# Cross-attention with folded weights: both weight folds in unsplit fp32, A folded first and W2 after the scores

**Trace summary.** One profiled execution on the slowest core, in us unless ns is written; L12 is line 12 of the kernel. 1 busy time (PEld: TensorE's weight loads), 2 busy tenths in 40 slices (PEclk: granted clock), 3 DMA queues, 4 the chain that ended last, 5 costly groups with the idle time before them and its releaser, 6 DMA issues.

```text
span 89.1 us, 1224 instructions; the slowest of 8 cores (87.3 to 89.1 us)
## 1 busy us (share of the span) xinstructions
PE 71.4 (80%) x395; PEld 63.0 (71%) x395; DVE 69.8 (78%) x156; ACT 49.8 (56%) x87; POOL 54.4 (61%) x60
## 2 busy tenths in 40 slices
PE   3949958998495998999999991394964999969980
PEld 3937627797584976899998890393953999769970
DVE  0037998996999699999966902999999999999560
ACT  5062249328966799494932899796682883220000
POOL 3008169998499999999899206699966039500000
PEclk9999999999999999999999999999999569999999
DMA  0979999999999999956700000000000000000342
GB/s 6 196 239 309 274 255 226 285 229 314 418 332 312 292 323 285 315 139 159 264 11 0 0 0 0 0 0 0 0 0 0 0 7 0 0 0 0 135 186 91
DMA packets 3574, 12.49 MB, mean 140 GB/s; under 512 B 528, under 2 KB 1168, under 8 KB 2928
## 3 DMA queue, kind: packets, MB, share of 16 engines
q1 hardware_dynamic: 3568, 12.41, 47.2%
HBM read 11.50 MB, written 0.92 MB: 139 GB/s over the span
## 4 chain that ended last, share of the span: by engine, by line
DVE 30%; PE 18%; DMA 16%; POOL 13%; ACT 9%; SPq 6%; issue 6%; POOLq 0%
DMA wq<-in_wq 16%; DVE prob L871 7%; PE ps L342 4%; ACT z L650 4%; DVE c_lo L749 4%; PE ps L344 4%; POOL z_rstd L1050 4%; PE ps L343 4%; PE ps L486 3%; DVE xt_lo L749 3%; POOL xw L1102 3%; POOL wq_lo L1023 2%; DVE a_lo L749 2%; DVE c_hi L894 2%; POOL rt_lo L1057 2%
## 5 line engine op out<-in xcount | busy, mean ns | idle before, releaser
L1063 POOL TENSOR_TENSOR z_lo<-z,z_hi 128x768 fp32r<-128x768 f32 x6 | 12.7, 2132 | 6.1 <-ACT z_hi L659 6.1
L502 PE MATMUL ps<-pt,z_hi 128*128 128x448 f32 x30 | 11.0, 405 | 0.0
L499 PE MATMUL ps<-pt,z_lo 128*128 128x224 f32 x36 | 9.5, 293 | 1.2 <-POOL z_lo L1063 1.2
L1018 POOL TENSOR_TENSOR wvd_lo<-wvd,wvd_hi 128x384 fp32r<-128x384 f32 x4 | 4.6, 1150 | 8.0 <-ACT wvd_hi L579 8.0
L499 PEld LDWEIGHTS ps<-pt,z_lo 128*128 128x128 f32 x36 | 7.7, 214 | 1.9 <-issue 1.2
L342 PE MATMUL ps<-rt_lo,g_hi 128*112 128x376 f32 x24 | 8.3, 347 | 0.1
L343 PE MATMUL ps<-rt_hi,g_lo 128*112 128x376 f32 x24 | 8.0, 334 | 0.0
L344 PE MATMUL ps<-rt_hi,g_hi 128*112 128x376 f32 x24 | 8.0, 334 | 0.0
L342 PE MATMUL ps<-wk_lo,wq_hi 128*128 128x386 f32 x16 | 5.6, 348 | 2.5 <-POOL wk_lo L1035 2.5
L486 PE MATMUL ps<-ident,prob 112*128 112x112 f32 x24 | 3.1, 276 | 5.5 <-DVE prob L871 5.5
L1068 POOL TENSOR_TENSOR w_lo<-w,w_hi 128x512 fp32r<-128x512 f32 x3 | 4.1, 1395 | 4.5 <-ACT w_hi L602 4.5
(11 more groups left out here) (118 smaller groups left out, 231.9 us busy)
## 6 DMA issues: line engine op xcount, KB each, us to landing
z<-in_ctx SPq DMA_DIRECT2D x2, 1152.0 KB, 20.7
raw_t<-in_ctx_cols SPq DMA_DIRECT2D x2, 1126.5 KB, 23.3
wvd<-in_wvd SPq DMA_DIRECT2D x4, 448.0 KB, 7.4
wq<-in_wq SPq DMA_DIRECT2D x4, 256.0 KB, 13.0
wd_rows<-in_wd_rows SPq DMA_DIRECT2D x1, 1024.0 KB, 22.1
x<-in_x SPq DMA_DIRECT2D x2, 448.0 KB, 13.8
x_cols<-in_x_cols SPq DMA_DIRECT2D x1, 896.0 KB, 5.3
wk<-in_wk SPq DMA_DIRECT2D x2, 384.0 KB, 10.2
```

Of the source, the lines that this page charges most:

```text
L499: last = nc.tensor.matmul(c_bank(b, k)[:, 0:N], z_lo[b][:, j, cols], pt[b][:, j, 0, :], start=False, stop=False)
L502: last = nc.tensor.matmul(c_bank(b, k), z_hi[b][:, j, cols], hi_lo, start=False, stop=j == MT - 1)
L1063: nc.gpsimd.tensor_tensor(z_lo[b][:, js, :], z[b][:, js, :], z_hi[b][:, js, :].bitcast(F32), ALU.subtract).then_inc(z_split[b], 1)
```

**Old kernel.**

- median of 3 runs: 92.74 us (92.72 to 92.97)
- the profiled execution: 90.92 us, span 89.1 us on the slowest core
- spans of the cores: 87.3 to 89.1 us
- TensorE matmuls busy: 71.4 us, 80%
- VectorE busy: 69.8 us, 78%
- GpSimd busy: 54.4 us, 61%
- ScalarE busy: 49.8 us, 56%
- chain that ended last: VectorE 30%, TensorE 18%, DMA 16%, GpSimd 13%, ScalarE 9%

**Computes.**

```python
qn  = layer_norm(x, g_q, be_q)            # x   (16, 224, 512)
kvn = layer_norm(ctx, g_kv, be_kv)        # ctx (16, 750, 384)
q = einsum('bnq,eq->bne', qn, Wq) + bq    # Wq (512, 512)
k = einsum('bmk,ek->bme', kvn, Wk) + bk   # Wk (512, 384)
v = einsum('bmk,ek->bme', kvn, Wv) + bv   # Wv (512, 384)
attn = softmax(einsum('bne,bme->bnm', q, k))
hidden = einsum('bne,fe->bnf', einsum('bnm,bme->bne', attn, v), Wd) + bd
return x + hidden                         # all fp32
```

**Change tried.** W2 and A are each multiplied with one fp32 matmul per tile in place of three fp32r ones; their hi and lo copies are gone, and centring wk is now written in place. wvd is loaded last. The A fold comes first on TensorE; the W2 fold is cut into three by k and stands between the scores and the first context product. Scaling x^T goes from ScalarE to VectorE and its hi copies to ScalarE, two hi copies of the raw context go to GpSimd, the second batch's statistics stand later on VectorE, the orders on ScalarE and GpSimd and the PSUM banks follow, and the SBUF layout changes. The core of the diff:

```diff
-WK = KD + 2
+WK = KD + 1
-W2_BANK0 = 0
+W2_BANKS = [7, 4, 4]
 @@ loads
-            load_wvd(0)
-            load_wvd(1)
             load_wk(0)
-            load_wvd(2)
-            load_wvd(3)
             load_wq(0)
             load_x(0)
             load_wq(1)
+            load_x(1)
             load_wk(1)
             load_wq(2)
-            load_x(1)
             load_wq(3)
             for b in range(PB):
+                sp.dma_start(raw_t[b][:], ctx_cols_in[b]).then_inc(ctx_t_loaded[b], 16)
                 sp.dma_start(z[b][:], ctx_in[b]).then_inc(ctx_loaded[b], 16)
-                sp.dma_start(raw_t[b][:], ctx_cols_in[b]).then_inc(ctx_t_loaded[b], 16)
-            sp.wait_ge(w2_filled, KC)
+            for e in range(EC):
+                load_wvd(e)
 @@ TensorE
-            def fold_w2(e):
-                def part(l, r, start, done):
-                    for k in range(KC):
-                        last = nc.tensor.matmul(ps[:, W2_BANK0 + k, :], l[:, e, k * P:(k + 1) * P], r[:, e, KD:],
-                                                start=start, stop=done)
...
-                part(wvd_hi, wvd_hi, e == 0, False)
-                part(wvd_hi, wvd_lo, False, False)
-                part(wvd_lo, wvd_hi, False, e == EC - 1)
+            def fold_w2(k):
+                if k == 0:
+                    pe.wait_ge(smax_ready, 2)
+                elif k == 2:
+                    pe.wait_ge(w2_ready, 2)
+                for e in range(EC):
+                    if k == 0:
+                        pe.wait_ge(wvd_loaded[e], 16)
+                    last = nc.tensor.matmul(ps[:, W2_BANKS[k], :], wvd[:, e, k * P:(k + 1) * P], wvd[:, e, KD:],
+                                            start=e == 0, stop=e == EC - 1)
+                last.then_inc(w2_filled, 1)
             def fold_a(e):
-                pe.wait_ge(wq_hi_ready, e + 1)
-                pe.wait_ge(wq_split, e + 1)
-                pe.wait_ge(wk_split, e + 1)
-                pe.wait_ge(ck_split, e + 1)
+                pe.wait_ge(wk_ready, e + 1)
+                pe.wait_ge(wq_loaded[e], 16)
+                pe.wait_ge(ck_ready, e + 1)
                 for qc in range(QC):
-                    last = product(ps[:, A_BANK0 + qc, 0:WK], wq_hi[:, e, cols], wq_lo[:, e, cols], wk_hi[:, e, :],
-                                   wk_lo[:, e, :], e == 0, e == EC - 1)
+                    last = nc.tensor.matmul(ps[:, A_BANK0 + qc, 0:WK], wq[:, e, qc * P:(qc + 1) * P], wkg[:, e, :],
+                                            start=e == 0, stop=e == EC - 1)
 @@ TensorE, order
-            for e in range(EC):
-                fold_w2(e)
-            for e in range(EC - 1):
-                fold_a(e)
-            for b in range(PB):
-                transpose_x(b)
-            fold_a(EC - 1)
+            fold_a(0)
+            fold_a(1)
+            transpose_x(0)
+            fold_a(2)
+            transpose_x(1)
+            fold_a(3)
...
+            score_tile(2)
+            score_tile(3)
+            fold_w2(0)
             spread_rows(1, 0)
-            score_part(2, 0)
             spread_rows(1, 1)
...
+            fold_w2(1)
             for f in range(PF):
                 transpose_p(0, f)
-            score_part(3, 2)
+            fold_w2(2)
             context(0, 0)
 @@ ScalarE, order
+            exp_tile(0)
+            normalise_z(0, range(0, 2))
+            exp_tile(1)
             hi_z(0, 0)
+            normalise_z(0, range(2, MT))
             hi_z(0, 1)
             hi_z(0, 2)
+            take_rows(1)
+            take_w2(0)
+            exp_tile(2)
+            exp_tile(3)
+            take_w2(1)
             for f in range(PF):
                 hi_pt(0, f)
+            take_w2(2)
+            normalise_z(1, range(4, MT))
+            for i in range(ZP):
+                hi_z(1, i)
 @@ VectorE, order
+            scale_xt(0)
...
             divide(0)
+            z_stats_of(1, range(MT))
+            z_variance(1)
             divide(1)
             normalise_z(1, range(4))
-            for f in range(PF):
-                lo_pt(0, f)
             max_tile(2)
             bias_tile(2)
             max_tile(3)
             bias_tile(3)
+            dot_c2(0)
+            dot_c2(1)
+            for f in range(PF):
+                lo_pt(0, f)
 @@ GpSimd, order
+            sum_ca(2)
+            sum_ca(3)
+            hi_rt(0, 1)
+            hi_rt(0, 2)
             lo_rt(0, 1)
-            rstd_z(0)
             lo_rt(0, 2)
...
-            rstd_z(1)
+            rstd_z(0)
             lo_rt(1, 1)
             pool.wait_ge(g_filled, KC)
             for b in range(PB):
                 last = nc.gpsimd.memset(prob[b][:, :, M:], 0.0)
             last.then_inc(prob_padded, 1)
+            rstd_z(1)
```

More of the change, by code:

```diff
@@ L47 @@
 NV = sum(n for _, n in VECTORS.values())
-W2_BANK0 = 0
+W2_BANKS = [7, 4, 4]
 A_BANK0 = 3
+CA_BANK = 7
 XT_BANKS = [0, 1, 2, 7]
 G_BANK0 = 0
-SMALL_BANK = 7
-T_BANK = 3
-K_ROW_BANKS = [3, 4]
+T_BANK = 1
+K_ROW_BANKS = [1, 2]
 ROW_PIECES = [(0, 4), (4, MT)]
-ROW_PLACES = [[(3, 0), (7, 256)], [(2, 0), (2, 0)]]
+ROW_BANKS = [[3, 2], [5, 6]]
 S_BANKS = [4, 6, 0, 2]
-PT_BANKS = [[4, 5, 6], [0, 1, 2]]
+PT_BANKS = [5, 6, 7]
 PF = MT // 2
-C_BANKS = [[7, 4, 5], [3, 6, 0]]
-H_BANKS = [1, 2, 7, 4, 3]
+C_BANKS = [[0, 1, 4], [2, 3, 5]]
+H_BANKS = [0, 1, 6, 7, 4]
 OUT_PIECES = [(f, 0, NB) for f in range(EC - 1)] + [(EC - 1, b * N, (b + 1) * N) for b in range(PB)]
@@ L115, in program @@
             rt_hi.append(sb(f"rt_hi{b}", [P, KC, M + 1], F32R))
+        z_hi = [sb(f"z_hi{b}", [P, MT, KD], F32R) for b in range(PB)]
+        rows = [sb(f"rows{b}", [NR, M]) for b in range(PB)]
         w2_hi = sb("w2_hi", [P, KC, E], F32R)
@@ L119, in program @@
         w2_lo = sb("w2_lo", [P, KC, E], F32R)
+        wvd = sb("wvd", [P, EC, KD + E])
+        wd_rows = sb("wd_rows", [P, EC, E])
+        g_hi, g_lo = (sb(n, [P, KC, NB], F32R) for n in ("g_hi", "g_lo"))
+        with ExitStack() as once:
+            wq, wk = sb("wq", [P, EC, QD], on=once), sb("wk", [P, EC, KD], on=once)
+            wkg = sb("wkg", [P, EC, WK], on=once)
+        pt = [sb(f"pt{b}", [P, MT, 2, N], F32R) for b in range(PB)]
+        with ExitStack() as once:
+            cw = sb("cw", [P, PB, KC, N], on=once)
+            c_hi, c_lo = (sb(n, [P, KC, NB], F32R, on=once) for n in ("c_hi", "c_lo"))
@@ L120, in program @@
+        xw = sb("xw", [P, QC, NB])
+        xt_hi, xt_lo = (sb(n, [P, QC, NB], F32R) for n in ("xt_hi", "xt_lo"))
+        with ExitStack() as once:
+            prob = [sb(f"prob{b}", [NR, NT, MP], on=once) for b in range(PB)]
         a_hi, a_lo = (sb(n, [P, QC, KD], F32R) for n in ("a_hi", "a_lo"))
         with ExitStack() as once:
[L124 to L137, removed]
-            for b in range(PB):
[L139 to L142, removed]
@@ L237, in program @@
         rt_hi_ready = sem("rt_hi_ready")
+        rt_hi_pool = sem("rt_hi_pool")
         rt_split = sem("rt_split")
@@ L267, in row_place @@
         def row_place(b, i):
[L268 to L273, removed]
+            j0, j1 = ROW_PIECES[i]
+            return ps[0:NR, ROW_BANKS[b][i], 0:(j1 - j0) * P]
         def rt_split_of(b, k):
@@ L279, in rt_split_of, with rt_hi_of @@
             return rt_split, RT_DVE.index((b, k)) + 1
-        def xt_hi_of(qc):
-            return (xt_hi_dve, qc + 1) if qc < XT_DVE else (xt_hi_act, qc - XT_DVE + 1)
+        def rt_hi_of(b, k):
+            if (b, k) in RT_HI_POOL:
+                return rt_hi_pool, RT_HI_POOL.index((b, k)) + 1
+            return rt_hi_ready, RT_HI_ACT.index((b, k)) + 1
         def c_bank(b, k):
             return ps[:, C_BANKS[b][k], 0:2 * N]
-        WD_DVE = 2
-        XT_DVE = 2
+        RT_HI_POOL = [(0, 1), (0, 2)]
+        RT_HI_ACT = [(0, 0), (1, 0), (1, 1), (1, 2)]
         RT_POOL = [(0, 1), (0, 2), (1, 1)]
@@ L387, in transpose_x @@
                 pe.wait_ge(ident_ready, 2)
+                if b == 0:
+                    pe.wait_ge(k_rows_ready, 2)
                 if b < PB - 1:
@@ L406, in fold_ca @@
                 for k in range(KC):
-                    last = nc.tensor.matmul(ps[:, SMALL_BANK, k:k + 1], ca_acc[:, k * P:(k + 1) * P], ones[:], start=True,
+                    last = nc.tensor.matmul(ps[:, CA_BANK, k:k + 1], ca_acc[:, k * P:(k + 1) * P], ones[:], start=True,
                                             stop=True)
@@ L440, in spread_rows @@
                     pe.wait_ge(u_ready, 1)
-                    pe.wait_ge(ca_ready, 1)
-                elif i == 1:
-                    pe.wait_ge(rows_ready, 2 * b + 1)
+                    pe.wait_ge(g_split, KC)
+                else:
+                    pe.wait_ge(smax_ready, NT)
                 for j in range(j0, j1):
@@ L453, in score_part @@
                 n0 = i * NR
-                if i == PB * NT - 1 and k == 0:
+                if i == 1 and k == 0:
+                    pe.wait_ge(ca_ready, 1)
+                if i == NT and k == 0:
```

(128 more changed lines are left out.)

153 lines of the change are left out of this document (28 added, 125 removed).

**Effect.** The kernel now needs 7.3% more time.

| | before | changed |
|---|---|---|
| median of 4 runs each, side by side | 92.85 us (92.72 to 93.27) | 98.31 us (97.43 to 99.04) |
| ratio | | 1.0734, 95% interval 1.0576 to 1.0892 |
| profiled execution, span of the slowest core | 90.92 us, 89.1 us | 98.72 us, 96.6 us |
| spans of the cores | 87.3 to 89.1 us | 92.4 to 96.6 us |

The change made the kernel slower, by 7% as the ratio has it; 85.4 us were forecast. Beside other experiments, on another chip, the changed kernel gave 1.0755 (1.0526 to 1.0984).

A forecast was written before the change was run, and what follows sets the result against it. Up to A, loads were taken as the bound (last wq piece at 20.3 us). Span 89.1 - 7.3 = 81.8 us, plus 3.6 to measured time, gave 85.4 us, range 82.2 to 88.8.

The forecast's parts named there:

- Loads no longer hold A: Start of TensorE's work: with wvd loaded last, A starts near 8.3 us and ends near 21, 8.5 us earlier.
- The price of unsplit fp32, 1.76 ns a column: Both folds on TensorE: at the warm-up's price per column, A and W2 take 10.8 us each.
- Statistics of the first batch (z_rstd) near 33 us, scores done near 44: Between A and W2: z_rstd of batch 0 comes near 33 us, against 37.7 before; scores end near 44.
- The other side, 96 us: W2 and batch 1's softmax run serially, lower clock behind gaps, folds at twice the price: adds some 11 us; slower 0.05.
- W2, the spreads and the transposes take 13 us to the first context product: Between scores and context: 13 us, W2 partly filling idle softmax slices; first context product near 57.5 us against 60.9.
- A stall of the second context product, some 2 us: Context: z's split begins on ScalarE after W2 is taken, stalling the second context some 2 us; it ends near 71.
- 10.3 us from the start of hidden to the end: Kernel's end: hidden starts near 71.5 us instead of 78.8, with the 10.3 us from there to the end as before.
- 3.6 us between span and measured time: Added after the last stage: 3.6 us on the forecast span of 81.8 us, giving 85.4 us measured time.

The follow-up runs named there:

- the version without gaps: Changed kernel with filler transposes, second batch's z normalised later and the end's order undone: 90.35 us in one execution, 97.35 to 98.76 in four others.

**Why the prediction was wrong.**

The kernel took 98.31 us against 92.85 (medians; ratio 1.0734), where 85.4 us were forecast. The main cause is the new order, not the fp32 products: W2's fold, which used to run while the loads of wq and wk came in, now stands between the scores and the first context product, where its products take 10.9 us of TensorE, and 12.0 us lie between these two stages that used to touch. Ahead of it the scores ended only 3.2 us earlier than before, behind it the context took 5.0 us less, and the end 3.6 us more: 7.5 us of span are lost on the slowest core. The new order has three losses on top of W2's place: lower clock behind new gaps, waits on VectorE beside GpSimd ahead of the second batch's softmax, and the order at the end. With fillers that keep TensorE busy in the gaps, the normalising moved behind GpSimd's parts and the end undone, and W2 left where the change puts it, one execution took 90.35 us beside 90.72 and 91.22 for the kernel before. There G starts 5.6 us earlier than before, the stretch from G to the last score is 3.4 us shorter and the context 4.9 us; the 11.9 us of W2's place and 1.0 us more ahead of hidden take nearly all of that back. The plan itself is worth little or nothing, and the losses are what made it slower.

- **Loads no longer hold A: right.** A started at 8.7 us (8.3 forecast), then never waited for a load, and its last product ended 7.3 us earlier than before (23.7 against 31.0). Of 8.5 us forecast, 1.6 came from a wrong reading: 29.4 us, taken for the end of A before, is the end of one of its products on the chain; the last ended at 31.0.
- **The price of unsplit fp32, 1.76 ns a column: right while TensorE has its full clock.** W2's 12 products took 10.9 us (10.8 forecast). A product of 385 columns takes 0.65 us against 0.176 for one fp32r pass, so an unsplit product costs more than the three passes it replaces. The Trainium skill, "FP8 and Floating Point Precision", TensorE Precision Notes, says that true fp32 takes four passes through the array; by these rows it costs 3.7.
- **Statistics of the first batch (z_rstd) near 33 us, scores done near 44: this is the step that failed.** z_rstd came at 41.1 us and the scores ended at 56.4, and these 12.4 us are most of the 14.8 by which the span was missed. The forecast gave the stretch from the end of A (21) to the last score 23 us, without saying of what, and let G follow A at once and TensorE keep its clock. A ended 2.7 us later than forecast, for lower clock in its first half. Then G waited 4.4 us for its operands, the hi copies of A behind those of x^T: a term put at nothing. G and the scores took 28.3 us instead of 23, 3.1 of the excess by lower clock; in the kernel before, without its wait of 3.4 us for the softmax and the transposes behind it, they took 24.3. With the fillers the scores still ended at 50.5 us, 6.5 later than forecast: A 1.9, the wait 2.3, G and the scores with fillers in them 2.3.
- **Part of the wait ahead of G is VectorE beside GpSimd.** On four of the eight cores VectorE's second lo part of x^T took 1.5 us beside GpSimd's lo parts of the raw context, and G waited 3.0 to 4.4 us; on the others it took 0.6 us and G waited 1.8 to 2.4.
- **The clock: kept out of the sum, and named by the sentence on the other side.** The new order left TensorE with gaps of 3.4, 4.4, 1.3 and 2.9 us, and at each TensorE ran 3.4 us or more at the lower clock (granted 0.50). That cost, on the slowest core, 2.9 us in A and 1.6 each in G, the scores and hidden, from the spacing of the matmuls. With 72 idle transposes in the four gaps the ratio to the kernel before fell from 1.07 to 1.042. That gain is not the clock's alone: the fillers also moved VectorE's and GpSimd's work apart, which by the traces gave 2.1 us ahead of G. The Trainium skill, "TensorE: Matmul & The Clock Gate", HAM oscillation, describes this return to 1.2 GHz behind idle stretches; the trace agrees, with 0.50 at the gap of 3.43 us, and after 1.29 us as well.
- **The other side, 96 us: nearest to the 98.31 measured, and given only a small chance.** It had the lower clock behind gaps, which is seen, and W2 and the second batch's softmax one after the other, which is seen in part: they lie beside each other, and the later of the two counts.
- **W2, the spreads and the transposes take 13 us to the first context product: right in size (12.0 us), wrong in what it hides.** Behind it lay a second chain of nearly the same length: VectorE normalises the second batch's z in 6.14 us, then come its maxima and exponentials, and only then does ScalarE take W2's second third, which frees the bank for the last third. With three quarters of W2 left out the kernel still took 96.6 to 99.0 us; TensorE just waited 5.3 us for that copy. Of two nearly equal limits, taking one away gives little.
- **Why the normalising took 6.14 us.** Three of the four instructions ran 1.96 to 1.98 us, as long as GpSimd's lo part of z beside them (1.92 to 1.96 us), the fourth 0.48; moved behind GpSimd's parts the four took 1.64 us together. In the kernel before they took 1.65 us beside such a part, and there GpSimd's took 3.67 us instead of 1.8: either engine can be the one that pays. The Trainium skill, "SBUF — State Buffer", SBUF: two separate sides, says that VectorE in a two-port mode and GpSimd hold one pair of ports in turn, for whole instructions; the two durations agree.
- **A stall of the second context product, some 2 us: wrong, but the whole was right.** The stall was 0.16 us; the context took 13.4 us from first to last, as forecast (57.5 to 71). The first context product of the kernel before, put at 60.9 us, had started at 59.5.
- **10.3 us from the start of hidden to the end: too short by 1.6,** all of it the lower clock. And hidden began 2.9 us after the context, not 0.5 us: with ScalarE's hi copies of W2 behind the scaling of the first batch's context again, and VectorE's last two dot products behind the second batch's, the wait fell to 1.6 us.
- **3.6 us between span and measured time: a mismatch.** It set the span of one execution against the median of others; within one execution it was 1.8 us before and is 2.1 us now. With 1.8 the forecast would have been 83.6 us, farther off.
- **Unsplit folds alone, in the old order,** took 92.09 us beside 90.36, ratio 1.018 (1.006 to 1.030). So the fp32 products are a small part of the loss, and leaving out the copies on VectorE, ScalarE and GpSimd gained nothing there: A ended at 34.0 us instead of 31.0, on a TensorE that was never idle from 6.8 us on.

What stays open: the shares don't add up exactly, since each loss hides part of the next. The version with all three undone rests on one execution of five and on the cores that kept their clock; the other executions took 97.35 to 98.76 us, and whether the fillers have a part in that isn't shown. The order at the end, undone alone, gave 1.0599 (1.0509 to 1.0688) beside 1.0755 (1.0526 to 1.0984), so by times alone its gain isn't shown. The later normalising was never run alone with all of W2. And no run left W2 out of the version without gaps: that its 10.9 us are the limit there is read from the trace.

**What to carry to other kernels.**

Before moving work off a load-bound stretch, write down every stage behind it with its own duration on the same engine: what was hidden under a wait costs its full time anywhere else. When a wait is taken away, look at which gaps it leaves on TensorE: here each cost its length and, on most cores, then some 3 us at half clock. When an order is moved, look at which VectorE and GpSimd instructions come to stand beside each other. And before crediting a gain to one engine, follow what else must be ready at the same point: here a bank that was freed behind another batch's softmax was as late as the matmuls themselves.

**What the runs showed of the hardware.**

- In the changed kernel a gap of 1.29 us ahead of the third score tile, after eight one-column products (0.85 us) and with gaps of 0.39 and 0.78 us in the 10 us ahead of it, was followed by the lower clock on 7 of the 8 cores. The gap of 2.9 us ahead of hidden was followed by it on 4 of 8. In the kernel before a gap of 3.37 us on the slowest core was not followed by a fall until 12 us later, while on another core the clock was at 0.50 from 58 to 62 us, right behind the same gap.
- The opposite also costs time: in the kernel with unsplit folds in the old order TensorE was busy without a break for 27 us and was granted 0.81 of its clock from about 15 to 30 us; on all eight cores the granted clock was 0.81 from 18 to 26 us.
- The clock record can miss a start at the lower clock. On two other cores of the changed kernel it says 1.00 from the start of A, yet on both the weight loads of successive passes are 0.64 us apart, against 0.325 us for matmuls later in A (weight loads of TensorE on one of the two, then windows):

```profile
10.57 0.34 PEld L355 LDWEIGHTS ps<-wkg,wq 128*128 128x128 f32 x1 [0.31 <-issue]
11.21 0.34 PEld L355 LDWEIGHTS ps<-wkg,wq 128*128 128x128 f32 x1 [0.30 <-issue]
```

```profile
10.00:11.00 1.00, 1.00 (x3) 1.00 0.95 248
```
